# Four graph layers: the grouped pass places its slots a step later, and layer 1's products run four pairs behind

**Trace summary.** How to read it: one execution, slowest core, us unless ns; L and a number is a source line. 1 busy time by engine, 2 the same in 40 slices (tenths; PEclk the granted TensorE clock), 3 DMA queues, 4 the chain that set the end, 5 groups by cost and what they waited for, 6 DMA issues and landing times.

```text
span 14784.1 us, 346590 instructions
## 1 busy us (share of the span) xinstructions
PE 10870.6 (74%) x110544; PEld 9587.7 (65%) x110545; DVE 8901.2 (60%) x17797; ACT 4565.7 (31%) x15049; POOL 7950.2 (54%) x7913
## 2 busy tenths in 40 slices
PE   5266666688888886799677676785777777777775
PEld 5255555566666665788655555664777777777775
DVE  9777777799999999899811111003444444444443
ACT  0155555555555554799600000001111111111111
POOL 0143434344444444688855555102777777777774
PEclk8699889999999998999899999996565555565555
DMA  9711111143434333211399999993222222222225
GB/s 354 95 31 31 31 31 31 32 141 136 138 137 138 137 133 119 47 32 32 81 386 387 371 387 377 392 406 112 76 76 75 76 76 76 76 76 76 76 76 53
DMA packets 2067650, 2072.94 MB, mean 140 GB/s; under 512 B 1358023, under 2 KB 1599305, under 8 KB 2057164
## 3 DMA queue, kind: packets, MB, share of 16 engines
q1 hardware_dynamic: 1494492, 759.83, 19.2%
q10 hardware_dynamic: 359536, 973.13, 17.2%
q0 software_dynamic: 212992, 332.69, 9.0%
HBM read 1453.81 MB, written 610.89 MB: 140 GB/s over the span
## 4 chain that ended last, share of the span: by engine, by line
DVE 21%; DMA 20%; issue 19%; PE 18%; POOL 13%; SPq 4%; DVEq 3%; ACT 2%; ACTq 1%; POOLq 0%
DMA area<-countfile 15%; POOL area L909 13%; DVE area L1742 5%; DVE area L1930 3%; PE bank L987 3%; PE bank L1175 2%; PE bank L1120 2%; DMA area<-fileA 2%; PE bank L1077 2%; PE bank L960 2%; PE bank L1158 2%; DMA area<-table,area 2%; ACT area L1219 2%; DVE area L1669 2%; DVE area L1726 2%
## 5 line engine op out<-in xcount | busy, mean ns | idle before, releaser
L790 POOL DMA_INDIRECT fileA<-area,posS x3328 | 4049.6, 1217 | 1279.1 <-issue 934.3
L909 POOL DMA_INDIRECT area<-table,area x3328 | 3380.1, 1016 | 1959.3 <-DMA area<-fileA 991.1
L1120 PE MATMUL bank<-area 128*128 128x128 f16 x28812 | 1969.6, 221 | 787.1 <-DMA area<-countfile 694.7
L1120 PEld LDWEIGHTS bank<-area 128*128 128x128 f16 x28812 | 1625.7, 98 | 1131.1 <-DMA area<-countfile 1058.3
L1175 PE MATMUL bank<-area 128*128 x6656 | 1526.5, 424 | 1111.8 <-DVE area L2087 1108.5
L1175 PEld LDWEIGHTS bank<-area 128*128 128x128 f32 x6656 | 1450.4, 330 | 1176.1 <-issue 1176.1
L1039 PE MATMUL bank<-area 128*128 128x261 f16 x9604 | 1959.7, 282 | 173.3 <-DVE area L1742 171.2
L784 POOL COPY posS<-area 128x8 int32 x416 | 148.3, 357 | 3480.3 <-DMA area<-fileB 3480.0
L1253 ACT ACTIVATE area<-bank 128x512 f16<-128x512 f32 (+1 forms) x2450 | 1441.7, 588 | 1221.2 <-PE bank L1023 1218.7
L1041 PE MATMUL bank<-area 128*128 128x131 f16 x9604 | 1811.2, 225 | 3.3 <-issue 3.1
L1742 DVE SCALAR_TENSOR_TENSOR area<-area,nsj 128x512 f16<-128x512 f32 (+1 forms) x2450 | 1665.2, 736 | 44.1 <-ACT area L1253 41.3
(11 more groups left out here) (287 smaller groups left out, 17823.4 us busy)
## 6 DMA issues: line engine op xcount, KB each, us to landing
area<-countfile ACTq DMA_DIRECT2D x2058, 448.0 KB
countfile<-area SPq DMA_DIRECT2D x686, 448.0 KB
fileA<-area SPq DMA_DIRECT2D x64, 1742.0 KB, 40.8
area<-fileA SPq DMA_DIRECT2D x416, 268.0 KB
area<-in_edge_attr SPq DMA_DIRECT2D x1664, 64.0 KB
fileA<-area,posS POOLq DMA_INDIRECT x3328
area<-table,area POOLq DMA_INDIRECT x3328
recB<-fileB SPq DMA_DIRECT2D x1664, 7.0 KB
```

Of the source, the lines that this page charges most:

```text
L790: pool.indirect_dma_start(fileA, bass.IndirectOffsetOnAxis(ap=posS[:, r, t:t + 1], axis=0), rowA[:, r, t, :], None).then_inc(s_scA[r], 16)
L909: pool.indirect_dma_start(gat[:, q, t, :], None, table[LAST], bass.IndirectOffsetOnAxis(ap=rec[:, q, t, A_IDX:A_IDX + 1].bitcast(I32), axi ...
L1120: mm = nc.tensor.matmul(bank[2 * par + h][:, 0:XW], cring[:, k % RINGC, j, h * P:h * P + P], X2[p % 2][:, a, :, :].rearrange("p k f -> p ( ...
```

**Timings so far.**

- median of three runs: 14746.53 us
- the profiled execution, its span: 14785.84 us, 14784.1 us
- busy: TensorE, VectorE, GpSimd, ScalarE: 10870.6, 8901.2, 7950.2, 4565.7 us
- slot placement (L987), 6656 matmuls, first part to last: 416 parts of 16
- granted clock, 1000 to 2500 us and 6000 to 7000 us: 0.90 and 1.00

**Reference program.**

```python
h = relu(layernorm(x)); x = x + L0(h)   # attention: softmax over the edges of each dst
h = relu(layernorm(x)); x = x + L1(h)   # segment_sum(dinv[row]*w*dinv[col]*h[col], row), w = (row != col)
h = relu(layernorm(x)); x = x + L2(h)   # three rounds of x = segment_sum(norm * x[row], col)
h = relu(layernorm(x)); x = x + L3(h)   # q.w.k products by edge, summed by src
```

**Change tried.** The products of a part's slot placement move on TensorE from between the next part's second and third group to behind its fourth. On VectorE the order in a round changes from keys and marks of the new part, slot additions of the old one, ranks to slots, to keys, ranks to slots, and then the slot additions with the two marks and the copy of the positions put between them. ScalarE's wait is tied to that copy. In layer 1 the products come `CTR - 1` = 4 pairs behind the counts instead of two.

```diff
+    BEHIND = CTR - 1
@@ TensorE, rank_tiles
                         ahead(r, q, k)
-                        if k == 1 and part_before(i, q, 1):
-                            into_slots(*part_before(i, q, 1))
+                    if part_before(i, q, 1):
+                        into_slots(*part_before(i, q, 1))
@@ TensorE, layer 1
-                    if pair_of(i, jj - 2):
-                        neighbours(*pair_of(i, jj - 2))
+                    if pair_of(i, jj - BEHIND):
+                        neighbours(*pair_of(i, jj - BEHIND))
...
-            for jj in (2 * NP - 2, 2 * NP - 1):
+            for jj in range(2 * NP - BEHIND, 2 * NP):
@@ ScalarE, read_ranks
-                            act.wait_ge(s_slot, n - 1)
+                            act.wait_ge(s_posw, n - 1)
@@ VectorE, keys_by_tile: the end of it becomes two functions
+            def wait_marks(i, q):
+                n = i * NPART + q
                 v.wait_ge(s_key, n + 1)
-                if not (first or second):
+                if not (isinstance(n, int) and n < 2):
                     v.wait_ge(s_placed, n - 1)
-                for r in range(2):
-                    a = nc.vector.tensor_tensor(marked[:, q % 2, r, :, :, :], ohkey0[:, q % 2, :, 0:NBLK, :],
-                                                by_group(lodw[:, r, :], NBLK), ALU.mult)
-                a.then_inc(s_bin, 1)
+            def mark(q, r):
+                return nc.vector.tensor_tensor(marked[:, q % 2, r, :, :, :], ohkey0[:, q % 2, :, 0:NBLK, :],
+                                               by_group(lodw[:, r, :], NBLK), ALU.mult)
+            def place(i, q):
+                nc.vector.tensor_copy(posI[:, bass.ds((i * NPART + q) * PT, PT)], rank[:, q % 2, :]).then_inc(s_posw, 1)
@@ VectorE, slots_of
                 v.wait_ge(s_seen, n * PG + PG)
-                nc.vector.tensor_copy(posI[:, bass.ds(n * PT, PT)], rank[:, q % 2, :]).then_inc(s_posw, 1)
@@ VectorE, keep_slots(i, q, between)
                     nc.vector.tensor_tensor(here, here, bank[6 + q % 2][:, k * NBLK:k * NBLK + NBLK], ALU.add).then_inc(s_kept, 1)
+                    between(k)
@@ VectorE, sort
-                    if part_after(i, q, 1):
-                        keys_by_tile(*part_after(i, q, 1))
-                    if part_before(i, q, 1):
-                        keep_slots(*part_before(i, q, 1))
+                    new, old = part_after(i, q, 1), part_before(i, q, 1)
+                    if new:
+                        keys_by_tile(*new)
                     slots_of(i, q)
+                    def beside(k):
+                        if new and k < 2:
+                            if k == 0:
+                                wait_marks(*new)
+                            a = mark(new[1], k)
+                            if k == 1:
+                                a.then_inc(s_bin, 1)
+                        if k == 2:
+                            place(i, q)
+                    if old:
+                        keep_slots(*old, beside)
+                    else:
+                        for k in range(PG):
+                            beside(k)
```

More of the change, by code:

```diff
@@ L1670, in slots_of, with keep_slots @@
                                         by_group(rank_lo[:, :], P), ALU.is_equal).then_inc(s_slot, 1)
-            def keep_slots(i, q):
+            def keep_slots(i, q, between):
                 n = i * NPART + q
@@ L1682, in keep_slots @@
                     nc.vector.tensor_tensor(here, here, bank[6 + q % 2][:, k * NBLK:k * NBLK + NBLK], ALU.add).then_inc(s_kept, 1)
+                    between(k)
             def sort(i):
                 for q in range(NPART):
-                    if part_after(i, q, 1):
-                        keys_by_tile(*part_after(i, q, 1))
-                    if part_before(i, q, 1):
-                        keep_slots(*part_before(i, q, 1))
+                    new, old = part_after(i, q, 1), part_before(i, q, 1)
+                    if new:
+                        keys_by_tile(*new)
                     slots_of(i, q)
+                    def beside(k):
[12 more added lines that the diff above has]
+                            beside(k)
             keys_by_tile(0, 0)
+            wait_marks(0, 0)
+            mark(0, 0)
+            mark(0, 1).then_inc(s_bin, 1)
             turns(v, ITERS, sort, last=1)
-            keep_slots(ITERS - 1, NPART - 1)
+            keep_slots(ITERS - 1, NPART - 1, lambda k: None)
             v.wait_ge(s_kept, NPP * PG)
```

**Predicted.** VectorE was taken to bound the grouped pass and set layer 1's pace. The pass terms summed to -0.16 us a part, some -65 us over 416 parts, with 5 us counted in layer 1: predicted 14680 us, range 14580 to 14770.

**Outcome.** Run time went down by 1.6%.

14513.27 us (median of four, 14510.62 to 14523.33) against 14747.12 us: 234 us less, ratio 0.9844 with a 95% interval of 0.9827 to 0.9861. The forecast had the direction right, but the time lies 67 us under its range.

What follows compares the result with a forecast made beforehand.

Steps and rivals of the forecast that it cites:

- VectorE as the bound: Grouped pass: VectorE sets the pace at 5.60 us a part and hardly waits for other engines.
- The three gaps of 0.15 us: VectorE's idle time between a part's slot additions, to go once other work stands there: -0.45 us a part.
- The wait for TensorE at the marks: VectorE's wait in the grouped pass, to go as slot products leave TensorE's middle: -0.16 us a part.
- The two counter-terms: VectorE, grouped pass: first addition idles longer behind the register load, +0.35 us; keys' address arithmetic less hidden, 0.1 us more.
- The strongest way to the other side: Longer load wait, keys' addresses 0.5 us: part 5.84 us, kernel about 14840 us; slower by over 0.2% given 0.13.
- Layer 1: VectorE sets the pace; two more pairs of distance remove waits that its masks cover: 5 us.

**Why the prediction was right in direction and too small.**

**The main cause.** VectorE sets the pace of the grouped pass, and the change put other work of VectorE (the two marks, multiplications of 0.57 us each, and the copy of the positions) between the four slot additions of a part, each of which waits for the one before. With the new order kept but that work put behind the additions, the pass took 2353.8 us instead of 2117.2 us, and the kernel 14802.2 us against 14796.0 us of the kernel before on the same chip: nothing of the gain was left but the 14 us of layer 1, and the pass alone was 20 us slower than before.

**VectorE as the bound: right.** Moving TensorE's slot products behind the fourth group, by itself, gave a ratio of 0.9999, and putting them back into the middle with everything else changed cost the pass 14 us of 217. Most of those 14 us are late starts of VectorE's first step from ranks to slots, 15.2 us in all against 3.7 us with the late place, mostly 0.13 us after a reading of ScalarE had ended. TensorE's mean granted clock in the pass rose from 0.90 to 0.94, but VectorE waits for none of its work there, so that does not explain the gain.

**The three gaps of 0.15 us: right as idle time, but half of the gain was missed.** The prediction counted 0.45 us of gaps away, summed all its terms to 0.16 us a part, and left VectorE's busy time as it was, so that the work that fills the gaps was costed at its full duration. That is the step that failed: the pass fell by 216.8 / 416 = 0.52 us a part. The table gives the pass by kernel, in us; idle is the pass less VectorE's busy time.

| | pass | VectorE busy | idle |
|---|---|---|---|
| before | 2334.0 | 1731.1 | 602.9 |
| changed | 2117.2 | 1610.6 | 506.6 |
| changed, nothing between the additions | 2353.8 | 1704.4 | 649.4 |
| before, marks between the additions | 2200.4 | 1624.5 | 575.9 |

Idle time fell by 96.3 us, 0.23 us a part over 416 parts, against the 0.16 us that the prediction summed. Busy time fell by 120.5 us, 0.29 us a part, which it did not foresee; 27 us of that came with the new order alone (1731.1 to 1704.4 us), the rest with the filling. The instructions hardly grew shorter: a slot addition took 257 and 254 ns in the mean, a mark 565 ns in both, and all durations of the pass add up to 1886 and 1875 us. So some 110 us of the 120 are overlap.

An addition of 0.26 us is followed by a mark after 0.18 us when the mark needs nothing of it, and by the next addition after 0.41 us when that one waits for it. The difference is about 0.23 us, not the 0.15 us that the trace prints as idle time; the prediction took the printed gap for the whole. The Trainium skill, "Perfetto Trace Analysis", section "DVE / Act Engine Instruction (TENSOR_ADD, Activation, etc)", has the profiler report an instruction until its writes are acknowledged, while the next may begin to prefetch its inputs when execution ends; bars that overlap by 0.08 us agree with that.

Not all of the 0.23 us is the price of waiting. The printed 0.15 us holds 0.07 us in which VectorE's queue works out the row of the next addition, which the program puts behind the wait. Where a step waits for the one before without such arithmetic, as from the ranks to the slots, starts lie 0.20 us apart for a duration of 0.17 us (1504.27 and 1504.47 us in the kernel before). How much of the gain would come by moving the arithmetic ahead of the wait alone was not run.

**The wait for TensorE at the marks (0.16 us a part): gone, but for another reason.** It was put down to the products leaving TensorE's middle. Moved alone, they left the wait at 0.16 us a part; with the products back in the middle and the rest changed, it was gone all the same; and with the old order and only the marks put between the additions, no idle time was left before the marks either. What took it away is that VectorE makes the marks later, behind the first additions.

**The two counter-terms: right in size, the second not in its cause.** The register load lies behind less work, and the first addition idles 0.81 us a part instead of 0.52 us (129.3 us over 250 parts); 0.30 us measured, 0.35 us forecast. The keys were to idle 0.1 us more in every part, because less work hides their address arithmetic. They idle 0.15 us instead of 0.01 us in the mean, but 29.4 of the 35.4 us are waits of 0.50 us in every fourth part, where VectorE's loop turns; before, the turn came behind the 0.69 us mask, and no such wait shows. That the mean is near 0.1 us is luck. The strongest way to the other side, a part of 5.84 us, did not come: a part took 5.08 us, and the load 0.965 us in the middle before and after.

**Layer 1: right in kind, low in size.** Its counts took 13.8 us less, in every run with four pairs of distance (1327.8 to 1328.0 us) and in none with two (1340.9 to 1341.7 us); 5 us were forecast. What the distance took away was VectorE's wait for TensorE before the first mask of a chunk, 23.3 us over the stage before and 2.5 us after:

```profile
L1928 DVE TENSOR_TENSOR area<-area,lo_b 128x1280 bf16<-128x1280 bf16 x490 | 403.1, 823 | 68.0 <-DMA area<-extra 30.6 <-PE bank L1077 23.3
```

```profile
L1954 DVE TENSOR_TENSOR area<-area,lo_b 128x1280 bf16<-128x1280 bf16 x490 | 402.5, 822 | 55.3 <-DMA area<-extra 30.6 <-PE bank L1078 2.5
```

All idle time before those masks fell by 12.7 us, near the 13.8 us that the stage lost. That VectorE sets the pace there is read from these waits; no run tests it.

In one sum: the pass -216.8 us, layer 1 -13.8 us, together -230.6 us of the 234 measured, against 65 and 5 us forecast. Of the 164 us that the forecast lacks, some 110 us are the overlap, 11 us shorter instructions, 31 us idle time in the pass and 9 us layer 1.

**What to carry to other kernels.**

Where one engine's in-order stream sets the pace and holds a chain of short dependent instructions, put independent work of the same engine between them: a filled gap gains about the start-to-start distance of dependent neighbours less that of independent ones (0.41 against 0.18 us here), so read starts, not printed gaps and durations. Cost a reordering by the distance of starts of each new pair of neighbours: three gaps of 0.23 us would be 0.69 us a part, and the round gained 0.55 us. Look also at what a gap holds; here half of it was address arithmetic behind a wait. And look at what a long register load lies behind before moving it; a test with the filling taken out, all else kept, tells filling from order.

**What the runs showed of the hardware.**

- A register load of four block numbers took 0.959 us at the least and 0.965 us in the middle on VectorE's queue in the kernel before and the changed one alike. The first addition came 1.48 us after the start of the instruction ahead of the load where that was a mask of 0.69 us (1506.00 less 1504.52 in the changed kernel), 1.51 us where it was one of 0.57 us, and 1.59 us after the start of the two marks of 1.04 us. The engine idled 0.78, 0.94 and 0.55 us: more work ahead hid more of the load.
- A releaser in the profile can be the wrong one where an engine waits both for a register and for a semaphore: 0.94 us stood as a wait for matmuls that had ended 0.97 us before.
- Two slot additions, each waiting for the one before and with 0.07 us of address arithmetic between them, started 0.41 us apart; an addition and a mark that needs nothing of it started 0.18 us apart, though the addition lasts 0.26 us.
- In layer 1 TensorE's busy time fell from 1209.0 to 1126.9 us with the same 19208 matmuls and a granted clock of 0.99 in both. With the pass changed and the distance left at two pairs it was 1209.1 us, so the distance alone did it; the stage grew 13.8 us shorter.
